# Full-size attention: separate semaphores for high and low transpositions, and four parts of 1024 keys

**Profile.** The page is one execution under the profiler, slowest core; times in us unless marked ns, Lnnn a source line. Parts: engine busy times, 40 slices in busy tenths (PEclk is TensorE's granted clock), DMA queues, the critical chain, the costliest instruction groups (busy, mean ns, idle before and its releaser), DMA issues. The chain is left out here.

```text
span 5839.8 us, 72585 instructions
## 1 busy us (share of the span) xinstructions
PE 5072.8 (87%) x22870; PEld 2672.6 (46%) x22870; DVE 4725.9 (81%) x6531; ACT 3539.7 (61%) x4252; POOL 4648.8 (80%) x2131
## 2 busy tenths in 40 slices
PE   6999899899899898999999897882679889899897
PEld 3444444444444444444444444530446556566565
DVE  7999999999999999999999997005876776766664
ACT  4666676676666666666665663000557767677676
POOL 6999999999999999999999995001457667577675
PEclk8999999999999999999999999795889999999999
DMA  5555555555555555555555552492689999999999
GB/s 181 190 197 197 191 192 197 188 197 193 189 198 193 191 197 193 192 198 195 192 201 196 191 200 104 202 408 42 157 143 188 182 171 188 164 184 189 183 187 209
DMA packets 1402945, 1102.02 MB, mean 189 GB/s; under 512 B 1211194, under 2 KB 1221074, under 8 KB 1394772
## 3 DMA queue, kind: packets, MB, share of 16 engines
q1 hardware_dynamic: 1398232, 1097.96, 66.4%
q10 hardware_dynamic: 4478, 1.25, 0.2%
HBM read 780.67 MB, written 21.09 MB: 137 GB/s over the span
## 5 line engine op out<-in xcount | busy, mean ns | idle before, releaser
L853 POOL TENSOR_TENSOR mamba_state<-mamba_state,mamba_c_row 128x1024 f32<-128x1024 f32 x1024 | 2402.2, 2366 | 87.9 <-DVE mamba_state L818 87.1
L703 PE MATMUL mamba_y_ps<-mamba_state,ident 128*128 128x512 f32 x4096 | 1956.2, 606 | 107.2 <-POOL mamba_state L853 106.6
L818 DVE TENSOR_TENSOR_SCAN mamba_state<-mamba_decay,mamba_b_ps 128x1024 f32<-128x1024 f32 x768 | 1756.0, 2286 | 152.5 <-ACT mamba_decay L788 65.4
L1986 POOL TENSOR_TENSOR l3s_el<-l3s_s_sb,l3s_eh 128x1024 f16<-128x1024 f32 x512 | 1090.4, 2142 | 516.2 <-ACT l3s_s_sb L1971 510.3
L703 PEld LDWEIGHTS mamba_y_ps<-mamba_state,ident 128*128 128x128 f32 x4096 | 766.7, 191 | 866.4 <-issue 619.4
L1994 DVE TENSOR_SCALAR_CACHE_REDUCE l3s_s_sb<-l3s_s_ps 128x512 f32<-128x512 f32 x1024 | 706.2, 691 | 408.2 <-PE l3s_s_ps L1930 386.6
L804 DVE TENSOR_TENSOR mamba_b_ps<-mamba_dtu,mamba_b_ps 128x1024 f32<-128x1024 f32 x768 | 927.5, 1208 | 4.2 <-PE mamba_b_ps L691 3.8
L1943 PE MATMUL l3s_o_ps<-l3s_vt,l3s_et 128*128 128x257 f16 x4096 | 813.1, 277 | 97.6 <-DMA l3s_et<-l3s_el 77.7
L788 ACT ACTIVATE mamba_decay<-mamba_dt,mamba_A 128x1016 f32<-128x1016 f32 x768 | 854.1, 1136 | 13.1 <-DVE mamba_state L818 6.4
L1970 ACT ACTIVATE l3s_eh<-l3s_s_sb,l3s_shift 128x1024 f16<-128x1024 f32 x512 | 585.5, 1144 | 418.0 <-DMA l3s_et<-l3s_el 312.7
L691 PE MATMUL mamba_b_ps<-mamba_bc,mamba_pick 128*128 128x512 f32 x1536 | 641.4, 499 | 143.3 <-DVE mamba_state L818 143.3
(11 more groups left out here) (330 smaller groups left out, 5953.0 us busy)
## 6 DMA issues: line engine op xcount, KB each, us to landing
mamba_c_row<-mamba_c_rows SPq DMA_DIRECT2D x1024, 512.0 KB, 3.7
mamba_b_row<-mamba_c_rows SPq DMA_DIRECT2D x256, 512.0 KB, 5.1
l_ring_a<-in_L_conv_W SPq DMA_DIRECT2D x28, 1024.0 KB, 10.9
l2b_ring_b<-in_L_conv_W SPq DMA_DIRECT2D x26, 1024.0 KB, 10.9
l_ring_a<-in_L_conv_W SPq DMA_DIRECT2D x14, 704.0 KB, 12.7
l2b_ring_b<-in_L_conv_W SPq DMA_DIRECT2D x13, 704.0 KB, 12.7
l_ring_a<-in_L_conv_W SPq DMA_DIRECT2D x14, 640.0 KB, 12.1
l2b_ring_b<-in_L_conv_W SPq DMA_DIRECT2D x13, 640.0 KB, 12.1
```

Source lines behind the costliest of these rows:

```text
L703: last = nc.tensor.matmul(y_ps[:, half(h)], C["ident"][:, :], state[:, s % STATES, half(h)], start=False, stop=(s == S - 1))
L818: nc.vector.tensor_tensor_scan(state[:, s % STATES, :], by, add, 0.0, ALU.mult, ALU.add).then_inc(s_scan, 1)
L853: nc.gpsimd.tensor_tensor(state[:, s % STATES, :], state[:, s % STATES, :], c_row[:, s % C_ROWS, :], ALU.mult).then_inc(s_hc, 1)
L1986: nc.gpsimd.tensor_tensor(el[:, part, off:off + EXPW], s_sb[:, par, j * EXPW:(j + 1) * EXPW], eh[:, part, off:off + EXPW], ALU.subtract).t ...
```

**Starting point.**

| | us |
|---|---|
| median of 3 runs | 5842.68 |
| lowest, highest | 5837.56, 5842.80 |
| profiled execution, its own time | 5841.63 |
| span of its profile | 5839.8 |
| TensorE, VectorE, GpSimd, ScalarE busy in the span | 5072.8, 4725.9, 4648.8, 3539.7 |

**Task.**

```python
def _attention(x):
    B, C, H, W = x.shape
    xf = x.reshape(B, C, H * W)
    scores = jnp.einsum('bcn,bcm->bnm', xf, xf)
    attn = jax.nn.softmax(scores, axis=-1)
    out = jnp.einsum('bnm,bcm->bcn', attn, xf)
    return out.reshape(B, C, H, W)

out = jnp.zeros_like(x)
for scale in (4, 2, 1):
    block = _attention(_avg_pool(x, scale))
    out = out + jax.image.resize(block, (B, C, H, W), method='bilinear')
```

**Patch.** The attention of full size works with four parts of 1024 keys per tile in place of two of 2048 (`PARTS` stays 2 for n = 1024 or less). The semaphore per slot becomes two, one for the high and one for the low transposition, each raised by 16; ScalarE waits for the high one before it writes `eh`, GpSimd for the low one before it writes `el`, and TensorE for both. ScalarE also waits for the subtraction of the tile before.

```diff
-    PARTS = min(2, NB)
+    PARTS = min(4, NB)
     KEYS = n // PARTS
     PMT = KEYS // P
     EXPW = min(2 * BANK, KEYS)
...
-        s_et = [sem(f"{tag}_exp_turned{i}") for i in range(2 * PARTS)]
+        s_eht = [sem(f"{tag}_exp_high_turned{i}") for i in range(2 * PARTS)]
+        s_elt = [sem(f"{tag}_exp_low_turned{i}") for i in range(2 * PARTS)]
...
         def turned(r, par):
 
-            return 16 * (r - par) + 32
+            return 8 * (r - par) + 16
 
 
         def turned_before(r, par):
 
-            return 16 * (r + par)
+            return 8 * (r + par)
...
                 if j == 0:
                     wait(pe, s_vt[part], 32 * (b + 1))
-                    wait(pe, s_et[slot], turned(r, par))
+                    wait(pe, s_eht[slot], turned(r, par))
+                    wait(pe, s_elt[slot], turned(r, par))
...
             if off == 0 and not is_first(b, i, 0):
-                wait(act, s_et[(1 - par) * PARTS + part], turned_before(r, par))
+                wait(act, s_eht[(1 - par) * PARTS + part], turned_before(r, par))
+            if not is_first(b, i, 0):
+                wait(act, s_el, (r - 1) * EXN + j + 1)
...
             if off == 0 and not is_first(b, i, 0):
-                wait(pool, s_et[(1 - par) * PARTS + part], turned_before(r, par))
+                wait(pool, s_elt[(1 - par) * PARTS + part], turned_before(r, par))
...
                             wait(sp, s_eh, ready)
-                            sp.dma_start_transpose(et[:, 0, slot, :, :], eh[:, part, :]).then_inc(s_et[slot], 16)
+                            sp.dma_start_transpose(et[:, 0, slot, :, :], eh[:, part, :]).then_inc(s_eht[slot], 16)
                             wait(sp, s_el, ready)
-                            sp.dma_start_transpose(et[:, 1, slot, :, :], el[:, part, :]).then_inc(s_et[slot], 16)
+                            sp.dma_start_transpose(et[:, 1, slot, :, :], el[:, part, :]).then_inc(s_elt[slot], 16)
```

**Effect.** New time over old: 0.9977, so close to no change.

| | us |
|---|---|
| before, median of 8 runs | 5842.47 (5836.59 to 5851.09) |
| after, median of 8 runs | 5828.96 (5822.98 to 5833.06) |
| ratio after / before, 95% interval | 0.9977 [0.9966, 0.9987] |
| profiled execution after, its span | 5827.52, 5825.5 |

The account below looks back on a forecast made before the run. The prediction took SyncE's issuing as the new bound: eight issues of 1.38 us (11.04) plus 0.31 for small loads, 11.35 us a tile, and up to 5 us an image for values, so about 11.4 a tile, 5850 us, range 5785 to 5930.

Parts of the forecast that it names:

- the loop through the low transposition: Full-size attention: ScalarE's high-buffer refill waits for the low transposition of 2048 keys, 11.3 us a tile; the change breaks this.
- The most that could be gained: Full-size attention: without that loop, tiles would lead toward TensorE's 10.4 to 10.6 us, some 100 us over 128 tiles.
- The 10.4 us: TensorE's time per full-size attention tile, about 10.4 us, from 455.72 us busy of 500 before the change.
- halving the size does not halve the issue: SyncE's queue: 1024 keys still take about 1.38 us each; eight give 11.04 us, small loads add 0.31, 11.35 a tile.
- The 1.55 us: SyncE's time to issue one transposition of 2048 keys when nothing is in its way, before the change.
- the small rest: Full-size attention: gain used up by SyncE's issues, about 11.4 us a tile, 5850 us in all; slower given 0.46.
- the extra value transpositions: Four more value transpositions at each image, issued on SyncE, add a further 5 us an image at most.
- every pause of SyncE as lost: Full-size attention: with SyncE needing 11.35 us a tile, any stall of SyncE is lost time; no separate size given.
- The 11.3 us: Full-size attention tile before the change, read between low-transposition landings at 4811.44 and 4822.77 us.
- the strongest way to a gain: SyncE issues near 1.25 us, tile 10.8 us, 0.5 us less over 128 tiles, 5780 us; faster overall given 0.36.

**Why the prediction was wrong.**

**The main cause of the outcome**: the change replaced one limit of 11.38 us a tile by another of 11.34 us, so that the steady tiles gained almost nothing; the 13.5 us that were gained come mostly from the tiles right behind the slow start of an image. Before, the next exponentials waited for the low transposition of 2048 keys (250.5 us of ScalarE's waits in 1,200 us of the stage). After, SyncE issues eight transpositions a tile, mostly of 1.28 to 1.34 us each, with gaps of about 0.1 us between them (12.6 us in 227). Two runs show that it is the issue: two transfers of 32 bytes added per tile made each steady tile 0.72 us longer, as much as their issue takes, and the kernel 5906.6 us; and with high and low of a part turned by one transposition, the same bytes in half the issues, a tile fell to 10.63 us and the kernel to 5749.4 us.

**That the loop through the low transposition would break**: right. This is the loop in which ScalarE may not refill its high buffer before the low transposition has landed; ScalarE's wait for it is gone. The most that could be gained, put at about 100 us at TensorE's pace of 10.4 to 10.6 us a tile, was about right too: with high and low turned by one transposition the tile took 10.63 us and the kernel 5749.41 us, 90.5 us less than before (5839.93 us in that comparison). The 10.4 us were read from 455.72 us busy of 500, a stretch in which an image changes and some tiles are slow. With the semaphores split and the two parts of 2048 keys kept, the broken loop gave only 29 us and a tile of 11.16 us.

**That halving the size does not halve the issue, so that SyncE needs 11.35 us a tile**: right. The half-size attention in the trace of the kernel before gave 1.33 and 1.30 us for 1024 keys; the changed kernel showed 1.28 and 1.34, and 11.35 us in all. The 1.55 us read for 2048 keys "when nothing is in its way" had one transposition still in flight (issued at 4808.16 us, 4.2 us to landing), which changes nothing in the sum.

**That the small rest would be a loss, 5850 us in all**: this is the step that failed. The prediction put the tile at 11.3 us before and 11.4 after, charged up to 5 us an image for the extra value transpositions, and took every pause of SyncE as lost. It took the steady rate for all 128 tiles. But in the first four tiles of the first three images VectorE prepares the next image, tiles take 17.5 to 22 us, and SyncE has pauses (15 to 24 us of the 73 to 78 us of each image's first four tiles) in which it issues everything that is ready. The extra issues, those of the values among them, cost nothing there (282.0 us in place of 286.7 for the first four tiles of all images). Behind them the next four or five tiles run at TensorE's pace of 10.6 us before the pace of SyncE shows: the five tiles in all four images took 218.4 us in place of 227.7, and nearly all of it (9.0 us) in the three images with the slow start. With four parts and the one semaphore kept, the same tiles took 218.7 us, so these 9 us are no accident of one trace; the 4.7 us of the first four tiles shrink to 1.5 there. That SyncE starts these tiles with nothing left over and then falls behind until the buffers are used up is the likely reason. It fits that with two more issues a tile only three tiles in place of four ran at 10.6 to 10.7 us in the first two images, but no run isolates it.

The steady tiles were mis-sized as well. The 11.3 us came from one pair of landings, 11.33 us apart; the mean before was 11.38 us, and after it was 11.34 us and not 11.4. Where a loss of about 0.1 us a tile was forecast, the other 91 steps took 1036.5 us in place of 1037.0. So a term of about -9 us, in one trace -14 us, was missing, and the loss in the steady tiles and the one of up to 20 us for the values were not there, beyond 2 us at the three changes of image (36.9 us in place of 34.7). The measured 5828.96 us lies inside the predicted range of 5785 to 5930 us, but on the faster side, where the text had put it on the slower.

**That the strongest way to a gain would be cheaper issues, near 1.25 us each, and 5780 us**: it did not happen, since the issues cost what the trace of the kernel before had shown. The kernel became faster by another way, in the tiles behind the first four of an image.

**How the two halves of the change share the effect**: split semaphores alone, with two parts, gave 5811.1 us; four parts alone gave 5830.8; both gave 5829.0. The two effects do not add up: with two parts the split gains 29 us, with four parts nothing that can be measured, as SyncE is then the limit either way. Four parts on top of the split lose 18 us. What held the kernel with the split and two parts seems to be a second loop, over two tiles (values, next scores, their maximum, exponentials, two subtractions, the landing of 2048 keys), which smaller parts would shorten at the price of issues. That second loop is read from the chain of waits of one run (tiles of 11.7 and 10.6 us in turn, and the low transposition back on the chain every 22.3 us) and was not isolated.

**Issue time beside transfer time**: a transposition of 1024 keys took 1.28 to 1.34 us to issue and 3.3 us from issue to landing, and the issue set the pace. The Trainium skill, page "DMA: Bandwidth & Descriptors", section "Issuing engines are not separate DMA queues", says that issuing from several engines only saves the time of initiating the DMA, "which is usually small relative to the DMA itself"; here it was not small. The Trainium skill, page "DMA: Bandwidth & Descriptors", section "Silent corruption: two transposing streams in flight at once", warns against transpositions in flight from two engines' queues, which bears on the obvious remedy of giving half of them to ScalarE's queue; no run here tried it.

**What to carry to other kernels.**

Before a transfer is cut into pieces, count the issues per period on the queue that makes them: a fixed part (over 1 us each here, by an estimate from 1.3 us for 1024 keys and 1.55 us for 2048) can become the limit that the finer pieces were to remove. If finer buffers are wanted, join what is ready at about the same time into one transfer; here that was worth 80 us beyond the change. And where a stage has slow spells (here at the start of each image), a queue that is full in the steady state can catch up in them, so the steady rate does not hold for the tiles behind.

**What the hardware showed that was not expected.**

The busy share of the DMA engines says little about what is left in them: it stood at 1.01 both before and after the change in the stretch from 4,800 to 4,900 us at 187 and 188 GB/s, and the kernel with joined transpositions moved 201 GB/s at 1.09. Nor does the length of one issue on SyncE: before the change, a transposition of 2048 keys took 1.55 us to issue when the one before had been issued 3.3 us earlier (at 4811.44 us), and the next one, which followed at once, took 3.05 us:

```profile
4808.16 1.77 SPq L2194 DMA_TRANSPOSE l3s_et<-l3s_eh  x1
4811.44 1.55 SPq L2196 DMA_TRANSPOSE l3s_et<-l3s_el  x1
4813.09 3.05 SPq L2194 DMA_TRANSPOSE l3s_et<-l3s_eh  x1
```

They were still no limit, since SyncE had 47 us of gaps in twenty tiles, while those of 1024 keys at 1.3 us were.
